# 32-head attention on one Trainium2 core: probabilities times values as one fp32 product instead of six bf16 products

### Which function is being tuned?

```python
q, k = rope(x @ Wq, pos), rope(ctx @ Wk, pos)      # 32 heads of 8
v    = ctx @ Wv
p    = softmax(q @ k.T / sqrt(8))                  # 128 x 128 for each head
x    = x + g * ((p @ v) @ Wout + bout)
```

### What was edited?

In the 32-head stage the three-way split goes: ScalarE writes one fp32 exponential, and `av` does one fp32 product for each head, with the fp32 probabilities as the stationary operand and the fp32 values (9 columns a head) moving, as the 16-head stages do. The steps `split` (VectorE, GpSimd) and `vsplit` (VectorE) go, and `av` comes 3 slots after the last score slot instead of 4. The probabilities have two buffers, where the bf16 parts had four.

```diff
-            parts = NS == 8
-            LAG = 4 if parts else 3
+            LAG = 3
...
-                if parts:
-                    v1, v2, v3 = (tile(n, [P, 3, NH, V], BF16) for n in ("v1", "v2", "v3"))
-                else:
-                    v1 = tile("vs", [P, 3, NH, V])
+                v1 = tile("vs", [P, 3, NH, V])
                 pT = tile("pT", [P, 2, 512])
-                if parts:
-                    pres = tile("pres", [P, 2, 512])
-                    p1, p2, p3 = (tile(n, [P, 4, 512], BF16) for n in ("p1", "p2", "p3"))
...
-                STAGES = [("attended", 1), ("add", 1), ("turn_max", 2), ("score", NS), ("split", NS), ("rstd", 2),
+                STAGES = [("attended", 1), ("add", 1), ("turn_max", 2), ("score", NS), ("rstd", 2),
...
-                    def split(b, u, r):                       # GpSimd
-
-                        pool.wait_ge(p_two.sem, p_two.at(b, u + 1))
-                        pool.tensor_tensor(p3[:, u % 4, :], pres[:, u % 2, :], p2[:, u % 4, :], ALU.subtract).then_inc(p_three.sem, 1)
...
-                        if parts:
-                            pe.wait_ge(p_three.sem, p_three.at(b, u + 1))
-                        else:
-                            pe.wait_ge(p_exp.sem, p_exp.at(b, u + 1))
+                        pe.wait_ge(p_exp.sem, p_exp.at(b, u + 1))
...
-                            if not parts:
-                                ins = pe.matmul(dst, pT[:, u % 2, c * P:(c + 1) * P], v1[:, r, h, :], start=True, stop=True)
-                                continue
-
-                            pairs = ((p1, v1), (p1, v2), (p1, v3), (p2, v1), (p2, v2), (p3, v1))
-                            for m, (pp, vv) in enumerate(pairs):
-                                ins = pe.matmul(dst, pp[:, u % 4, c * P:(c + 1) * P], vv[:, r, h, :], start=(m == 0),
-                                                stop=(m == len(pairs) - 1))
+                            ins = pe.matmul(dst, pT[:, u % 2, c * P:(c + 1) * P], v1[:, r, h, :], start=True, stop=True)
...
-                    def split(b, u, r):                       # VectorE
...
-                        ch.link(dve.tensor_tensor(pres[:, u % 2, :], pT[:, u % 2, :], p1[:, u % 4, :], ALU.subtract))
-                        dve.tensor_copy(p2[:, u % 4, :], pres[:, u % 2, :]).then_inc(p_two.sem, 1)
-
-                    def vsplit(b, n, r):                      # VectorE
...
-                        ch.link(dve.tensor_tensor(left, values_in_psum(), features(v1[:, r, :, :]), ALU.subtract))
-                        ch.link(dve.tensor_copy(features(v2[:, r, :, :]), left))
-                        dve.tensor_tensor(features(v3[:, r, :, :]), left, features(v2[:, r, :, :]), ALU.subtract).then_inc(v_sb.sem, 1)
...
-                        act.activation(p1[:, u % 4, :], PS[2 + u % 2][:, :], ACT.Exp, scale=float(HD) ** -0.5)
                         act.activation(pT[:, u % 2, :], PS[2 + u % 2][:, :], ACT.Exp, scale=float(HD) ** -0.5).then_inc(p_exp.sem, 1)
```

More of the change, by code:

```diff
@@ L118, in build @@
         sq_done = count("sq_done")
-        p_sum, p_two, p_three, v_one = (count(n) for n in ("p_sum", "p_two", "p_three", "v_one"))
+        p_sum = count("p_sum")
         gained, zeroed = count("gained"), count("zeroed")
@@ L186, in build @@
                      out_ps=out_ps, x_done=x_done, gu_ps=gu_ps, silu_done=silu_done, h_done=h_done,
-                     down_ps=down_ps, sq_done=sq_done, gained=gained, zeroed=zeroed, p_sum=p_sum, p_two=p_two, p_three=p_three, v_one=v_one, s_max=s_max, m_pad=m_pad, mT_ps=mT_ps, mT_sb=mT_sb,
+                     down_ps=down_ps, sq_done=sq_done, gained=gained, zeroed=zeroed, p_sum=p_sum, s_max=s_max, m_pad=m_pad, mT_ps=mT_ps, mT_sb=mT_sb,
                      st_ps=st_ps, ctx_loaded=ctx_loaded, q_ps=q_ps, qT_sb=qT_sb,
@@ L379, in small_attention @@
             segs = ((0, MAIN), (MAIN, TOK)) if seg else ((0, TOK),)
-            parts = NS == 8
-            LAG = 4 if parts else 3
+            LAG = 3
             OFF = dict(project=-10 if NS == 4 else -9, heads=-9 if NS == 4 else -8, turn=-4, value=-1, score=0, pad_max=NS - 1, turn_max=NS,
-                       score_t=NS + 1, split=NS + 2, vsplit=-1, copy_x=-12 if NS == 4 else -16,
+                       score_t=NS + 1, copy_x=-12 if NS == 4 else -16,
                        rstd=-9 if NS == 4 else -8, av=NS + LAG, attended=2 * NS + LAG, turn_out=2 * NS + LAG + 1, out=2 * NS + LAG + 2,
@@ L394, in small_attention @@
             begin(BATCH, copied=1, ctx_loaded=0 if causal else 16 * len(segs), qk_ps=1, v_ps=1, qk_pad=1, qkT_ps=4,
-                  qkT_sb=4, v_sb=1, s_ps=NS, s_max=NS, m_pad=1, mT_ps=2, mT_sb=2, st_ps=NS, p_exp=NS, p_two=NS * parts, p_three=NS * parts, v_one=int(parts), av_ps=NS,
+                  qkT_sb=4, v_sb=1, s_ps=NS, s_max=NS, m_pad=1, mT_ps=2, mT_sb=2, st_ps=NS, p_exp=NS, av_ps=NS,
                   o_tok=1, oT_ps=1, oT_sb=1, out_ps=1, x_done=1, rstd_in=2 * seg, rstd_out=2 * seg,
@@ L423, in small_attention @@
                 aT = tile("aT", [P, KD, TOK]) if causal else None
-                vres = tile("vres", [P, DIM]) if parts else None
                 vbias = w(s, "bv") if seg else None
@@ L436, in slot_ops @@
                                 yield stage, back, n
-                STAGES = [("attended", 1), ("add", 1), ("turn_max", 2), ("score", NS), ("split", NS), ("rstd", 2),
+                STAGES = [("attended", 1), ("add", 1), ("turn_max", 2), ("score", NS), ("rstd", 2),
                           ("copy_x", 1), ("score_t", NS), ("av", NS), ("pad_max", 1), ("turn", 4), ("turn_out", 1), ("out", 1), ("mod", int(causal)),
-                          ("value", 1), ("vsplit", 1), ("project", 1), ("heads", 3)]
+                          ("value", 1), ("project", 1), ("heads", 3)]
                 def features(part):
@@ L507, in _ @@
                         pool.memset(cs[:, :, :, :], 0.0)
-                    if parts:
-                        pool.memset(v2[:, :, :, :], 0.0)
-                        pool.memset(v3[:, :, :, :], 0.0)
                     pool.memset(v1[:, :, :, :], 1.0).then_inc(pool_step.sem, 1)
@@ L530, in head_rstd @@
                         pool.tensor_tensor(hrstd[:, n, :], hvar[:, n, :], MHALF[:, 0:NH], ALU.pow).then_inc(rstd_out.sem, 1)
-                    def split(b, u, r):
-                        pool.wait_ge(p_two.sem, p_two.at(b, u + 1))
-                        pool.tensor_tensor(p3[:, u % 4, :], pres[:, u % 2, :], p2[:, u % 4, :], ALU.subtract).then_inc(p_three.sem, 1)
                     stages = dict(copy_x=copy_x)
-                    if parts:
-                        stages["split"] = split
                     if seg:
@@ L856, in score @@
                         ins.then_inc(s_max.sem, 1)
-                    def split(b, u, r):
[L860 to L866, removed]
-                        ch.link(dve.tensor_tensor(pres[:, u % 2, :], pT[:, u % 2, :], p1[:, u % 4, :], ALU.subtract))
-                        dve.tensor_copy(p2[:, u % 4, :], pres[:, u % 2, :]).then_inc(p_two.sem, 1)
-                    def vsplit(b, n, r):
[L871 to L874, removed]
-                        ch.link(dve.tensor_tensor(left, values_in_psum(), features(v1[:, r, :, :]), ALU.subtract))
-                        ch.link(dve.tensor_copy(features(v2[:, r, :, :]), left))
-                        dve.tensor_tensor(features(v3[:, r, :, :]), left, features(v2[:, r, :, :]), ALU.subtract).then_inc(v_sb.sem, 1)
                     def pad_max(b, n, r):
@@ L940, in end_of_period @@
                         chain[0].close()
-                    splits = dict(split=split, vsplit=vsplit) if parts else {}
-                    run(dve, dict(score=score, **splits, pad_max=pad_max, heads=heads, attended=attended, add=add), start_of_period, end_of_period)
+                    run(dve, dict(score=score, pad_max=pad_max, heads=heads, attended=attended, add=add), start_of_period, end_of_period)
                 @block.scalar
@@ L961, in value @@
                             act.wait_ge(av_ps.sem, av_ps.at(b - 3, NS))
-                        act.copy(features(v1[:, r, :, :]), values_in_psum()).then_inc((v_one if parts else v_sb).sem, 1)
+                        act.copy(features(v1[:, r, :, :]), values_in_psum()).then_inc(v_sb.sem, 1)
                     def score_t(b, u, r):
                         act.wait_ge(st_ps.sem, st_ps.at(b, u + 1))
[L966 to L976, removed]
-                        elif not (isinstance(b, int) and b == 0):
[L978 to L983, removed]
-                        act.activation(p1[:, u % 4, :], PS[2 + u % 2][:, :], ACT.Exp, scale=float(HD) ** -0.5)
+                        if u >= 2:
+                            act.wait_ge(av_ps.sem, av_ps.at(b, u - 1))
+                        elif not (isinstance(b, int) and b == 0):
+                            act.wait_ge(av_ps.sem, av_ps.at(b - 1, NS + u - 1))
```

### Where does the old version spend its time?

One profiled execution on the slowest core, in us unless ns is written; L12 is line 12 of the kernel. 1 busy time (PEld: TensorE's weight loads), 2 busy tenths in 40 slices (PEclk: granted clock), 3 DMA queues, 4 the chain that ended last, 5 costly groups with the idle time before them and its releaser, 6 DMA issues. The chain is left out here.

```text
span 3827.6 us, 56160 instructions
## 1 busy us (share of the span) xinstructions
PE 3167.1 (83%) x19986; PEld 2555.2 (67%) x19986; DVE 2129.3 (56%) x4451; ACT 1218.1 (32%) x2067; POOL 841.3 (22%) x639
## 2 busy tenths in 40 slices
PE   5777764599995999988889998794778789999998
PEld 4666652388885777767566666684666667777777
DVE  5777777433225322166456555466676356666665
ACT  2444432333442222221455555321233122222221
POOL 2333330011111000021233333222332022221221
PEclk6666656799998887799999999897677599999999
DMA  1000000100001000000000000001000000000000
GB/s 59 4 4 4 3 34 0 73 1 3 3 0 44 1 0 0 1 4 34 25 3 1 1 1 1 24 1 36 4 4 3 1 34 17 16 33 16 16 0 22
DMA packets 13337, 50.75 MB, mean 13 GB/s; under 512 B 5953, under 2 KB 9025, under 8 KB 9874
## 3 DMA queue, kind: packets, MB, share of 16 engines
q1 hardware_dynamic: 13202, 48.90, 3.5%
HBM read 46.80 MB, written 2.10 MB: 13 GB/s over the span
## 5 line engine op out<-in xcount | busy, mean ns | idle before, releaser
L1553 ACT ACTIVATE H<-PS 128x512 f32<-128x512 f32 x224 | 134.0, 598 | 834.7 <-PE PS L1485 834.7
L1485 PE MATMUL PS<-XHI,WHI 128*128 128x512 f32 x896 | 354.2, 395 | 32.0 <-POOL WLO L1562 32.0
L1601 DVE TENSOR_TENSOR H<-H,PS 128x512 f32<-128x512 f32 x224 | 152.9, 683 | 378.3 <-ACT H L1553 378.3
L1485 PE MATMUL PS<-XHI,WLO 128*128 128x512 f32 x896 | 353.4, 394 | 0.0
L1485 PE MATMUL PS<-XLO,WHI 128*128 128x512 f32 x896 | 350.5, 391 | 0.0
L853 DVE TENSOR_REDUCE nmax<-PS 128x4 f32<-128x512 f32 (+1 forms) x320 | 180.8, 582 | 299.2 <-PE PS L649 291.6
L1501 PE MATMUL PS<-WHI,HHI 128*128 128x256 f32 x896 | 261.8, 292 | 70.3 <-DVE HLO L1606 70.3
L1568 POOL TENSOR_TENSOR XLO<-XNT,XHI 128x1024 fp32r<-128x1024 f32 x59 | 143.6, 2435 | 758.2 <-ACT XHI L1530 758.2
L1606 DVE TENSOR_TENSOR HLO<-H,HHI 128x512 fp32r<-128x512 f32 x224 | 271.5, 1212 | 7.7
L1501 PE MATMUL PS<-WLO,HHI 128*128 128x256 f32 x896 | 253.2, 283 | 0.0
L1501 PE MATMUL PS<-WHI,HLO 128*128 128x256 f32 x896 | 253.1, 283 | 0.0
(11 more groups left out here) (262 smaller groups left out, 7169.2 us busy)
## 6 DMA issues: line engine op xcount, KB each, us to landing
WREG<-experts SPq DMA_DIRECT2D x8, 1536.0 KB, 6.0
WREG<-weights SPq DMA_DIRECT2D x4, 1536.0 KB, 8.2
WREG<-weights SPq DMA_DIRECT2D x2, 2129.0 KB, 10.5
WREG<-weights SPq DMA_DIRECT2D x2, 2048.5 KB, 9.3
WO<-wo SPq DMA_DIRECT2D x2, 2048.0 KB, 7.7
WREG<-weights SPq DMA_DIRECT2D x2, 1540.0 KB, 8.4
WREG<-weights SPq DMA_DIRECT2D x2, 1089.0 KB, 6.0
WREG<-weights SPq DMA_DIRECT2D x2, 1088.0 KB, 8.2
```

The costliest lines, as they stand in the source:

```text
L1485: ins = pe.matmul(bank[:, :], gate_or_up(wt, a, which, k, f), xt[:, t % 2, k, :], start=(k == 0 and m == 0 and not (mod and which == 0)), ...
L1553: act.activation(H[:, n % 2, :], PS[n % 2][:, :], ACT.Silu).then_inc(silu_done.sem, 1)
L1601: ch.link(dve.tensor_tensor(h, h, PS[2 + n % 2][:, :], ALU.mult))
```

### How long did it take before?

| | before |
|---|---|
| median time | 3829.83 us |
| span of the profiled execution | 3827.6 us |
| TensorE matmul busy | 3167.1 us (83%) |
| TensorE weight load busy | 2555.2 us (67%) |
| VectorE busy | 2129.3 us (56%) |
| ScalarE busy | 1218.1 us (32%) |
| GpSimd busy | 841.3 us (22%) |

### What was expected?

TensorE was to replace VectorE as the 32-head attention's bound: at clock 0.75, 22.7 us plus 1.8 us stalls make 24.5 us per element against 29.2, saving 4.7 us times 16, about 75 us: 3754 us, 8 in 10 between 3710 and 3818.

### Faster or slower?

New time over old: 1.0025, so close to no change.

The changed kernel takes 3838.01 us (median of 7 runs, 3836.11 to 3842.56 us), beside 3829.84 us for the kernel before: a ratio of 1.0025 with a 95% interval of 1.0015 to 1.0035. It is slightly slower, although VectorE lost 193 us of work.

What follows compares the result with a forecast made beforehand.

Steps and rivals of the forecast that it cites:

- VectorE paced the loop: 32-head attention: VectorE, working in order, holds up TensorE 5.36 us per element; 10.6 of its about 22 us go.
- the 75 us of the forecast: 32-head attention: whole saving, 4.7 us per element times 16, with the clock at 0.75.
- TensorE becomes the bound, at 0.92 or 1.73 us a group: 32-head attention: four fp32 products take 0.92 us at full clock, 1.73 at half; eight groups 7.4 or 13.8 us.
- The stalls: 32-head attention: short TensorE waits remaining behind VectorE's head work, 1.8 us per element.
- The clock rises to 0.75: 32-head attention: TensorE's granted clock goes from 0.61 to 0.75, half the time at each level, 22.7 us per element.
- At the clock of now nothing is won: 32-head attention: if the clock stays at 0.61, an element takes 27.4 plus 1.8 us, no gain.
- TensorE's other work: 32-head attention: TensorE's work besides the bf16 groups, 15.4 us per element; about 10 at full clock, 18.8 at half.
- The way to the other side: 32-head attention: stalls keep the clock at half, 32.6 us per element, end 55 us later, 3885 us; slower given 0.12.

### Why was the prediction wrong?

**The main cause of the outcome.** The change gives about as much as it takes, because the fp32 products run at a clock that did not rise. With six bf16 products and the lighter work of the other engines the kernel took 0.9809 of the time before; with the fp32 products and the old splits it took 1.0194; with both it takes 1.0025. The loss is TensorE's: four fp32 products cost 1.73 us at half clock, the 24 bf16 products that they replace 0.66 us, eight times per element. TensorE, busy 73% of the loop before (256.07 of 350 us), is now busy 93% (325.42 us) at the same granted clock of 0.61, and an element takes 30.7 us as before. What decides the sign is the end of the stage: its last three elements take 78.8 us in place of 62.9, with TensorE without a gap from 500 to 540 us at a clock of 0.50, against 7.6 us won at the start. With the bf16 products and the lighter work those three took 57.4 us, so it is the fp32 products that lengthen them.

**VectorE paced the loop: right.** The forecast took 10.6 us of vector work per element away. With the bf16 products kept and that work gone, together with GpSimd's subtraction and ScalarE's second exponential, an element took 25.8 us in place of 30.7 and the kernel 1.9% less time, about 73 us. That this is close to the 75 us of the forecast is chance: those were the gain of the whole change at a risen clock, and the relief alone had no price.

**TensorE becomes the bound, at 0.92 or 1.73 us a group: right.** The groups take 0.91 and 1.73 us. The stalls, put at 1.8 us per element, are 29.5 us over 16 elements, 1.8 us each.

**The clock rises to 0.75: wrong, and this is the step that failed.** The forecast argued from the causal stage, the first of the two with 16 heads, where TensorE is busy 97% and the granted clock 0.79, that a TensorE as busy here would be granted about as much. It was granted 0.61, no more than with TensorE busy 73%. Busy share was taken as what earns the clock, and it is not: with the waits scheduled away TensorE was busy 400 of 400 us at 0.59. What the array does in that time matters: with the same weight loads and the same order, but 126 columns moved by each product in place of 9, the clock was 0.78 and the time 3761 us, close to the 3754 us that had been forecast for 0.75 (an element took 26.6 us, where the forecast had 24.5, but it was reckoned from 29.2 us and the true start was 30.7). The two stages differ in this too, though that it explains their clocks is argued and was not run: the causal one puts products of 512 columns for its mask ahead of each set of scores and moves 17 columns per head; the 32-head one has scores on 24 rows and moves 9.

The trace of the kernel before already spoke against the busy share, in its second 16-head stage (windows view: length, PE, PEld, DVE, ACT, POOL, PEclk):

```profile
2750.00:2800.00 50.00, 40.02 (x287) 32.52 (x286) 38.85 (x122) 16.97 (x33) 16.99 (x9) 0.86 0.02 5
2800.00:2850.00 50.00, 36.09 (x248) 29.30 (x248) 37.50 (x113) 14.62 (x28) 18.20 (x11) 0.83 0.01 3
```

TensorE is busy 80% and 72% there, less than in the causal stage, at clocks of 0.86 and 0.83. This stage has no mask products; it moves 34 columns per head and has scores on 48 rows, so products of 512 columns are not needed for such a clock. Which of rows and columns counts for how much was not run beyond the one widening.

The Trainium skill, "TensorE: Matmul & The Clock Gate", section "Part 1: The HAM clock gate", lets a sustained busy TensorE run at full clock and describes idle gaps as what brings it down. By the busy time of a profile this case disagrees: 40 us without a gap, from 500 to 540 us of the changed kernel, stayed at 0.50 from end to end. The measurement decides.

**At the clock of now nothing is won: right in kind.** The forecast worked this case out as 27.4 us of TensorE's work plus 1.8 us of stalls per element, 29.2 us. The loop has 30.7: 28.5 us busy (325.42 of 350 us) and 2.2 us idle. TensorE's other work, put at 15.4 us, was set too low by some 1.7 us, an estimate: before, 256.07 of 350 us busy at 30.7 us per element are 22.5 us, and eight bf16 groups at 0.66 us from start to start take 5.3 of them. The forecast took off 6.3 us, the groups' busy time, whose ends overlap the next work, and it had 29.2 us per element as a mean over a stretch that held part of the quick last elements. That quick end was not looked at by itself, and there the kernel before was far below the mean: 25.6, 21.3 and 15.9 us for its last three elements, where the changed one needs 28.7, 27.2 and 22.9.

**The way to the other side**, half clock throughout and 3885 us, came true only for the end of the stage.

### What carries over to other kernels?

Price products by what a group of the same type takes in a trace, not by how many there are: with 9 columns moved, one fp32 product per head cost 2.6 times as much as six bf16 ones (1.73 against 0.66 us for four heads, at half clock; 0.91 against 0.61 at full). A stage that turns to TensorE as its bound is best costed at the clock of a stage with the same kind of products; the busy share of a stage with wider ones misled here. And where a loop's pace comes out even, look at its first and last rounds by themselves.

### What did the runs show of the hardware?

- The granted clock stayed at half through 40 us of unbroken TensorE work, and, with the waits scheduled away, at 0.59 in the mean through 400 us, where the work was weight loads and products of 9 columns beside 24-row scores.
- More work made the kernel faster: fourteen times the columns in each product brought 3838 us down to 3761 us, because the clock rose from 0.61 to 0.78 while a group grew only from 1.73 to 1.86 us at half clock.
- The groups of 24 bf16 products hardly feel the clock: 0.66 us at half, and 0.61 us at full (from 309.79 to 310.40 us in the kernel before). The fp32 groups nearly double, from 0.91 to 1.73 us, so a low clock weighs on one form and not on the other.
